# A two-layer gated transformer on one core: sharing three PSUM banks between probabilities and routing work, a DMA on another queue, wider slot-table entries, fewer drains

## Chip, core and metric

One core of a Trainium2 chip runs the whole program. The metric is the device time of one execution in microseconds (us), the median over runs. The profile shows one execution of its own.

## What is computed

Two layers work on x, 8 batches of 512 tokens of 256 features. Each adds a gated attention over a context and then a gated mixture of experts. The change lies in layer 1 almost alone:

```python
# layer 1 attention, 16 heads of 16
q = (xq @ Wq.T + bq).reshape(B, N, 16, 16).transpose(0, 2, 1, 3)      # k from xk, v from xv likewise
scores = jnp.einsum('bhnd,bhmd->bhnm', q, k) * 16 ** -0.5
out = jnp.einsum('bhnm,bhmd->bhnd', jax.nn.softmax(scores, axis=-1), v)
x = x + tanh(g_xattn[1]) * (out.transpose(0, 2, 1, 3).reshape(B, N, 256) @ Wo.T)
# layer 1 experts: 8 experts, hidden size 704, the best 2 for each of 4096 tokens
scores = jax.nn.softmax(xt @ Wg.T, axis=-1)
w, idx = jax.lax.top_k(scores, 2)
w = w / (w.sum(axis=-1, keepdims=True) + 1e-20)
h = silu(xt @ W1[e].T) * (xt @ W3[e].T);  y += w[e] * (h @ W2[e].T)   # for the two chosen e
```

The query and the routed rows xt are layer-normalised x. A kernel may order the work as it likes.

## The kernel before

The program is a chain of blocks; each block gives every engine its own instruction list, and at its end all engines meet. GpSimd ends each block with a drain. The order: constants, attention of layer 0, its routing, its experts (`moe_0`, 64 experts, ends at line 697's block), a small block that clears semaphores (`clear_counters`, line 63), the projections of layer 1 (`project_1`), the attention of layer 1 with the routing of its experts (`attention_1`, line 1266; the block's end is recorded on line 1286), and the experts of layer 1 (`experts_1`, block end on line 2074).

**Attention of layer 1.** Its unit is a group: one batch and four of the 16 heads, so 32 groups, four to a batch. A group is worked in four steps (b = 0 to 3, 128 rows each) of four heads (j). Software pipelining makes part k of the program do a step of several groups at once:

- TensorE computes the scores of group k (`maxima_scores`, L1646) into three PSUM banks in turn, and VectorE takes each row's maximum (`maximum`, L1866), negated.
- GpSimd splits the maxima into three bf16 parts (`cuts`, L1592 to L1602), TensorE turns them (`maxima_rows`, L1678), ScalarE copies them out (L1785), and a DMA issued by GpSimd (`spread`, L1584) writes them under the group's queries, once for each head. A score matmul then subtracts the maximum by itself.
- Eight steps later TensorE computes the same scores, transposed and with the maximum subtracted (`probability_scores`, L1656), into two more banks in turn. ScalarE takes the exponential (`probability`, L1792), and one step after that comes the product with V (`times_v`, L1665), which accumulates in bank O. Sums are copied out (L1807), turned (L1689, bank X) and divided (L1874, L1878).

**Pieces.** When the four groups of a batch are done, the rest of that batch's work is cut into 17 pieces, one for each later step: TensorE's pieces are 0, 1 (turn the attention, L1701), 2, 3 (output projection, L1714), 7, 8 (turn the normalised rows, L1726), 9 (router logits, L1734) and 14 (places in the experts' lists, L1747); ScalarE copies or exponentiates in 1, 2, 8, 9, 11; VectorE adds the residual (3, 4; L1892), takes statistics (4, 5), normalises (6, 7), and routes (10, 12 to 16). All pieces use one PSUM bank, E, so each of TensorE's pieces waits until the one before has been read. On ScalarE and VectorE a piece stands behind the second head of its step:

```python
for b in range(CT):
    for j in range(HG):
        if live[0]:
            maximum(k, w, b, j)
        if j == 1:
            for q, batch in piece(CT * w + b, n, done):
```

**Slot table.** Each token has two slots, places in the lists of its two experts. GpSimd writes the token's number (`scatter`, L1611 and L1619) into a table in HBM with entries of 4 bytes, eight indirect DMAs of 128 entries for each batch, three in part w = 3 and five in the next two; before the next batch's slots are written, VectorE waits for them. The table is first filled with a spare token's number (L1492). In `experts_1` SyncE loads 128 entries (L2132), GpSimd gathers the rows they name (L2156), TensorE, ScalarE and VectorE work one block of 128 rows (71 blocks), and GpSimd adds the result to the output by an indirect DMA (L2178).

**Queues.** SyncE issues, in order within part k: the routed rows' store (part w = 3, L1516), a quarter of an expert's weights (L1511), v of a later group (L1484), six loads of q and k (L1476, L1478), these after a wait for all probability scores of group k - 2; then in w = 0 the store of x, and in w = 1 the load of x of the next batch. GpSimd issues the spreading DMA and the scatters.

## Time and profile before

| | |
|---|---|
| runs | 1977.7, 1985.36, 1987.84 us; median 1985.36 |
| profiled execution | 1968.24 us; its span, first to last instruction, 1966.4 us |
| mean granted TensorE clock | 0.908 of full speed |
| TensorE busy | 1659.2 us (84%) |
| VectorE, ScalarE, GpSimd busy | 932.2, 691.4, 514.2 us |

Busy times are sums over the span; matmuls are pipelined and their ends are modelled, so a busy TensorE is not one at its peak. PE is TensorE, PEld its weight loads, DVE VectorE, ACT ScalarE, POOL GpSimd, SP SyncE; a q behind the name means the engine's instruction queue. "Idle before" names the one whose signal ended an idle time.

### The profile page before, as it was taken

What the parts mean: (1) busy time and instruction counts of PE and PEld (TensorE: products, weight loads), DVE (VectorE), ACT (ScalarE), POOL (GpSimd) and SP (SyncE); (2) the same over time, 40 slices, a digit from 0 to 9 for tenths busy, and PEclk for the clock granted to TensorE, in tenths of its full rate; (3) what the DMA queues carried; (4) which work ended last, traced back from release to release, by engine and by line L of the source; (5) the groups of instructions that cost most, each with busy time, mean ns of one, the idle gap of its engine ahead of it and who ended that gap; (6) DMA issues with size and microseconds to landing.
All of it is one profiled execution on the core that took longest, in us unless ns stands there. A gap on an engine that the chain in (4) does not pass through costs nothing. (4 is left out here: it accounts for less than half of the span.)

```text
span 1966.4 us, 28343 instructions
## 1 busy us (share of the span) xinstructions
PE 1659.2 (84%) x7445; PEld 970.7 (49%) x7446; DVE 932.2 (47%) x2261; ACT 691.4 (35%) x1411; POOL 514.2 (26%) x607
## 2 busy tenths in 40 slices
PE   7997559577639769998899899718999999999998
PEld 4665436355525422333333333315666666666665
DVE  3656778300017768777768686222223222232222
ACT  2221111133315526665556566402222222222222
POOL 0001100377740111112212221322323323233232
PEclk9998569889759969999999999958999999999999
DMA  3003230267758993458456564411112122121121
GB/s 134 32 22 155 99 97 0 66 157 164 158 127 247 314 235 78 94 133 122 117 109 130 105 127 96 127 17 25 31 29 33 30 30 32 27 33 30 30 32 25
DMA packets 166719, 179.51 MB, mean 91 GB/s; under 512 B 32257, under 2 KB 142242, under 8 KB 165634
## 3 DMA queue, kind: packets, MB, share of 16 engines
q1 hardware_dynamic: 138722, 143.69, 28.4%
q0 software_dynamic: 26944, 34.69, 10.8%
q8 instruction: 29, 0.48, 0.1%
q10 hardware_dynamic: 992, 0.40, 0.1%
q14 instruction: 32, 0.26, 0.1%
HBM read 113.42 MB, written 63.66 MB: 90 GB/s over the span
## 5 line engine op out<-in xcount | busy, mean ns | idle before, releaser
L1866 DVE TENSOR_REDUCE t_nm<-t_ps 128x1 f32<-128x512 f32 x512 | 322.9, 684 | 117.8 <-PE t_ps L1646 106.8
L2202 PE MATMUL d_ps<-W,d_xT 128*128 x1136 | 368.4, 467 | 1.2 <-ACT d_xT L2254 1.2
L1792 ACT ACTIVATE t_pr<-t_ps 128x512 f32<-128x512 f32 x512 | 281.5, 598 | 163.4 <-PE t_ps L1656 152.0
L2293 DVE SCALAR_TENSOR_TENSOR d_a<-d_th,d_ps 128x352 f32<-128x352 f32 x142 | 74.0, 521 | 462.5 <-ACT d_th L2263 359.0
L2202 PEld LDWEIGHTS d_ps<-W,d_xT 128*128 128x128 f32 x1136 | 205.5, 191 | 116.0 <-issue 26.2
L1656 PE MATMUL t_ps<-W 108*128 108x512 bf16 x512 | 201.6, 396 | 38.4 <-DMA W<-t_mT 25.0
L1646 PE MATMUL t_ps<-W 96*128 96x512 bf16 x512 | 206.4, 406 | 21.4 <-DMA W<-qk 18.8
L2241 PE MATMUL d_ps<-W,d_bT 128*128 (+1 forms) x852 | 213.9, 393 | 1.7 <-issue 0.8
L2156 POOL DMA_INDIRECT d_xg<-rows,d_idx x71 | 70.2, 988 | 415.1 <-DMA d_idx<-slots 365.5
L2241 PEld LDWEIGHTS d_ps<-W,d_bT 128*128 128x128 f32 (+1 forms) x852 | 150.1, 189 | 46.8 <-issue 29.4
L1665 PE MATMUL t_ps<-t_pr,t_va 128*32 128x512 f32 x1024 | 141.6, 627 | 0.0
L2178 POOL DMA_INDIRECT out<-d_y,d_idx x71 | 112.8, 1589 | 53.0 <-ACT d_y L2284 29.5
L1656 PEld LDWEIGHTS t_ps<-W 108*128 108x128 bf16 x512 | 50.0, 98 | 152.0 <-ACT t_pr L1792 106.2
L1646 PEld LDWEIGHTS t_ps<-W 96*128 96x128 bf16 x512 | 51.2, 100 | 113.4 <-DVE t_nm L1866 46.2
L794 POOL DMA_INDIRECT acc<-e_y,slots x64 | 92.0, 1438 | 27.1 <-issue 19.3
L2284 ACT ACTIVATE d_y<-d_ps,d_xg 128x256 f32<-128x256 f32 x71 | 33.7, 474 | 180.9 <-PE d_ps L2241 180.9
L784 POOL DMA_INDIRECT e_xg<-rows,slots x64 | 59.8, 934 | 113.6 <-DVE slots L941 94.3
L947 DVE SCALAR_TENSOR_TENSOR x<-e_ps,gate,x 128x256 f32<-128x256 f32 x32 | 13.6, 477 | 157.4 <-PE e_ps L823 157.4
L2263 ACT ACTIVATE d_th<-d_ps 128x352 f32<-128x352 f32 x71 | 33.0, 464 | 147.0 <-PE d_ps L2202 147.0
L2275 ACT ACTIVATE d_th<-d_ps 128x352 f32<-128x352 f32 x71 | 33.0, 464 | 138.7 <-PE d_ps L2202 138.7
L2298 DVE TENSOR_TENSOR d_b<-d_a,d_ps 128x352 f32<-128x352 f32 x142 | 73.9, 520 | 6.5
L1619 POOL DMA_INDIRECT slots<-f_src,f_dst x64 | 64.6, 1009 | 33.0 <-issue 19.0
(240 smaller groups left out, 2270.8 us busy)
## 6 DMA issues: line engine op xcount, KB each, us to landing
e_w<-in_w SPq DMA_DIRECT2D x128, 128.0 KB, 2.8
qk<-p_part SPq DMA_DIRECT2D x96, 128.0 KB, 3.2
W<-qk SPq DMA_DIRECT2D x64, 192.0 KB, 4.2
acc<-b_zero SPq DMA_DIRECT2D x8, 1024.0 KB, 10.7
p_acc<-acc SPq DMA_DIRECT2D x16, 512.0 KB, 5.6
v_heads<-p_v SPq DMA_DIRECT2D x8, 1024.0 KB, 5.3
W<-qk SPq DMA_DIRECT2D x64, 128.0 KB, 4.2
t_va<-v_heads SPq DMA_DIRECT2D x32, 256.0 KB, 5.2
```

Of the source, the lines that this page charges most:

```text
L794: pool.indirect_dma_start(m.acc[e % 2], bass.IndirectOffsetOnAxis(ap=m.slots0[:, e:e + 1], axis=0), y[u][:, :], None, compute_op=ALU.add). ...
L1646: pe.matmul(ps[:, turn(NBANK, g, x), :], qs[g][0:KS, j, b * P:(b + 1) * P], ks[g][0:KS, j, :], start=True, stop=True).then_inc(s_done, 1)
L1656: pe.matmul(ps[:, NBANK + turn(NPB, g, x), :], ks[g][0:KS + MR, j, b * P:(b + 1) * P], qs[g][0:KS + MR, j, :], start=True, stop=True).then ...
L1665: last = pe.matmul(ps[j * VW:(j + 1) * VW, O, :], va[g][:, b, j * VW:(j + 1) * VW], pr[:, (HG * b + j) % NPR, :], start=(b == 0), stop=(b ...
L1792: act.activation(pr[:, x % NPR, :], ps[:, NBANK + turn(NPB, g, x), :], ACT.Exp, scale=float(HD) ** -0.5)\
L1866: dve.tensor_reduce(nm[u][:, x:x + 1], ps[:, turn(NBANK, g, x), :], AX.X, ALU.max, negate=True)\
L2156: pool.indirect_dma_start(xg[g][:, :], None, m.rows1[:, :], bass.IndirectOffsetOnAxis(ap=idx[g][:, :], axis=0)).then_inc(x_in[g], 16)
L2178: pool.indirect_dma_start(m.sums, bass.IndirectOffsetOnAxis(ap=idx[gg][:, :], axis=0), y[gg][:, :], None, compute_op=ALU.add).then_inc(add ...
L2202: last = pe.matmul(ps[:, HB + 2 * half + w, 0:HH], xT[u][:, d, :], m.W[:, bass.ds(off + ((w * DT + d) * H2 + half * HH), HH)], start=(d == ...
L2241: last = pe.matmul(ps[:, YB, 0:D], bT[u][0:rows, f, :], m.W[0:rows, bass.ds(off2 + (2 * DT * H2 + f * D), D)], start=(f == 0), stop=(f == ...
L2293: dve.scalar_tensor_tensor(a[:, half, :], th[:, half, :], 1.0, ps[:, HB + 2 * half, 0:HH], ALU.add, ALU.mult)\
L2298: dve.tensor_tensor(b[u][:, half, :], a[:, half, :], ps[:, HB + 2 * half + 1, 0:HH], ALU.mult)\
```

## The change

- **Banks.** Bank E is gone. Probabilities have three banks, and a step takes five places in the turn over them: four for its heads and one for its piece, whether there is one or not. Each place waits for the last user of its bank: a probability matmul for the exponential of an earlier one, or for the reader of the piece that had the bank (`piece_read`); a piece for the exponential of the second head of its own step (`piece_bank_free`), and where there are no probabilities for earlier pieces' readers.
- **Order of pieces.** On ScalarE and VectorE a piece now stands ahead of its step's four heads. Slots (piece 15) come before gates (piece 16).
- **Spreading DMA.** SyncE issues it, behind weights, v and the rows' store and ahead of q and k.
- **Slot table.** An entry has 64 bytes (16 copies of the number). The filling value is made in the memory of expert 0's weights and stored contiguously, 2 MB; SyncE waits for it before part 8 loads weights there.
- **Drains.** The blocks of `moe_0`, `attention_1` and `experts_1` end without GpSimd's drain.

```diff
-        block = ctx.enter_context(nc.Block())
+        block = ctx.enter_context(nc.Block(no_gpsimd_drain=True))
...
-    NBANK, NPB = 3, 2
+    NBANK, NPB = 3, 3
...
-        spare = sb("f_spare", [P, 2, P], I32)
+        spare = m.W[:, 0:SLOTS // P * SLOT].bitcast(I32).rearrange("p (r s a) -> p r s a", r=SLOTS // P // P, a=SLOT)
-        src = sb("f_src", [P, CT], I32)
+        src = sb("f_src", [P, CT, SLOT], I32)
...
+        ROUND = CT * NB
+        def p_bank(s, j):
+            return NBANK + ((HG + 1) * s + j) % NPB
+        def bank_of(q):
+            return p_bank((q + 3 * CT) % ROUND, HG)
+        def turn_before(s, j):
+            at = (HG + 1) * s + j
+            for back in range(1, 2 * NPB):
+                step, place = divmod(at - back, HG + 1)
+                if p_bank(step % ROUND, place) == p_bank(s, j):
+                    return step, place
...
+            def spread(k, g):
+                sp.wait_ge(mT_out, k + 1)
+                apart(m, sp)
+                sp.dma_start(qs[g][KS:KS + MR, :, :],
+                             mT[KS:KS + MR, :].unsqueeze(1).to_broadcast([MR, HG, S])).then_inc(mT_spread, 16)
...
-            pool.iota(spare[:, :, :], pattern=[[0, 2], [1, P]], base=T, channel_multiplier=0).then_inc(made, 1)
+            pool.iota(spare, pattern=[[0, SLOTS // P // P], [1, P], [0, SLOT]], base=T, channel_multiplier=0).then_inc(made, 1)
...
+            def piece_read(s, n, done):
+                if s < 0:
+                    s, n, done = s + ROUND, n - 1, done[1:] + [False]
+                for q, b in piece(s, n, done):
+                    if q in (0, 1):
+                        pe.wait_ge(aT_out, 2 * b + q + 1)
+                    elif q in (2, 3):
+                        pe.wait_ge(x_done, 2 * b + q - 1)
...
+            def piece_bank_free(s, n, k, b, scores, done):
+                if scores:
+                    step, place = turn_before(s, HG)
+                    pe.wait_ge(p_done, STEPS * k + HG * b + place + 1)
+                    return
+                pe.wait_ge(p_done, STEPS * GROUPS)
...
-                at_least(pe, p_done, STEPS * k + before(NPB, g, x))
+                step, place = turn_before(s, j)
+                if place == HG:
+                    piece_read(step, n, done)
+                else:
+                    at_least(pe, p_done, STEPS * k + HG * (b - s + step) + place + 1)
...
                 for b in range(CT):
+                    for q, batch in piece(CT * w + b, n, done):
+                        if q == 3:
+                            added(batch, 0)
...
                     for j in range(HG):
                         if live[0]:
                             maximum(k, w, b, j)
-                        if j == 1:
-                            for q, batch in piece(CT * w + b, n, done):
```

What moves on SyncE, in part w = 1 of the loop: first the store of x of part w = 0, then the W3T load, the v load and the next loads of q and k (W<-qk). Before:

```order
L1531 ISA
L1532 ISA
L1532 DMA out<-f_x 128x4x256
L1511 ISA
L1511 DMA W<-in_W3T 128x2x704
L1484 ISA
L1484 DMA t_va<-v_heads 128x4x128
L1528 ISA
L1476 ISA
L1476 DMA W<-qk 48x2048
L1478 DMA W<-qk 48x2048
L1476 DMA W<-qk 32x2048
```

Now, from the same store on:

```order
L1565 ISA
L1565 DMA out<-f_x 128x4x256
L1533 ISA
L1533 DMA W<-in_W3T 128x2x704
L1506 ISA
L1506 DMA t_va<-v_heads 128x4x128
L1537 REGISTER_ALU
L1539 DMA W<-t_mT 12x4x512
L1561 REGISTER_ALU
L1498 ISA
L1498 DMA W<-qk 48x2048
L1500 DMA W<-qk 48x2048
```

The spreading DMA (W<-t_mT) with its wait stands between the v load and the loads of q and k.

On VectorE, the piece with gates (L1970 to L1979), then the one with slots (L1987 on), among the maxima (L1866) and the division (L1874, L1878), behind the choice of experts. Before:

```order
L1965 CAST f_chosen_bf<-f_chosen 128x32
L1866 TENSOR_REDUCE t_nm<-t_ps 128x1 x4
L1970 TENSOR_TENSOR f_wgt<-f_chosen,f_score 128x32
L1972 TENSOR_REDUCE f_wsum<-f_wgt 128x4
L1974 TENSOR_SCALAR f_wsum<-f_wsum 128x4
L1976 RECIPROCAL f_wrec<-f_wsum 128x4
L1979 SCALAR_TENSOR_TENSOR f_row<-f_wgt,half_gate,f_wrec 128x4x8
L1866 TENSOR_REDUCE t_nm<-t_ps 128x1 x2
L1874 RECIPROCAL t_rec<-t_ps 128x16
L1878 TENSOR_TENSOR f_att<-t_ps,t_rec 128x4x64
L1866 TENSOR_REDUCE t_nm<-t_ps 128x1 x2
L1987 TENSOR_TENSOR f_slot<-t_ps,next_slot 128x32
```

Now maxima are L1916, the division L1924 and L1928, slots L2037 to L2050:

```order
L2015 CAST f_chosen_bf<-f_chosen 128x32
L1916 TENSOR_REDUCE t_nm<-t_ps 128x1 x4
L2037 TENSOR_TENSOR f_slot<-t_ps,next_slot 128x32
L2040 TENSOR_TENSOR next_slot<-next_slot,t_ps 128x8
L2042 TENSOR_TENSOR f_both<-f_chosen,f_slot 128x32
L2044 TENSOR_REDUCE f_high<-f_both 128x4
L2045 TENSOR_REDUCE f_total<-f_both 128x4
L2049 CAST f_dst<-f_high 128x4
L2050 TENSOR_TENSOR f_dst<-f_total,f_high 128x4
L1916 TENSOR_REDUCE t_nm<-t_ps 128x1 x4
L1924 RECIPROCAL t_rec<-t_ps 128x16
L1928 TENSOR_TENSOR f_att<-t_ps,t_rec 128x4x64
```

Pieces no longer split a step's four maxima in two, and slots have gates' place.

On SyncE at the start of the attention stage, behind the first loads: filling the slot table (slots), two rows of zeros, and the next loads of q and k. Before:

```order
L1490 DMA f_wg<-in_WgT 128x2x8
L1492 DMA slots<-f_spare 128x256
L1494 DMA slots<-f_spare 1x128
L1496 DMA rows<-f_zero 128x264
L1497 DMA out<-f_zero 128x256
L1476 DMA W<-qk 48x2048
L1478 DMA W<-qk 48x2048
```

Now:

```order
L1512 DMA f_wg<-in_WgT 128x2x8
L1514 DMA slots<-W 128x4096
L1516 DMA slots<-W 1x2048
L1518 DMA rows<-f_zero 128x264
L1519 DMA out<-f_zero 128x256
L1539 DMA W<-t_mT 12x4x512 x2
L1498 DMA W<-qk 48x2048
```

The table's filling has 4096 columns instead of 256, and the first two spreading DMAs stand behind it.

## Rows read from the trace of the kernel before

**Rows 1.** Windows: busy us (x count) PE, PEld, DVE, ACT, POOL, clock, DMA share, GB/s.

```profile
721.00:1262.00 541.00, 499.54 (x2720) 180.30 (x2720) 392.54 (x890) 328.96 (x611) 112.97 (x259) 0.95 0.54 110
...
1340.00:1966.00 626.00, 615.95 (x2547) 420.48 (x2545) 175.80 (x426) 156.86 (x354) 179.11 (x138) 1.00 0.19 30
```

**Rows 2.** Waits, 795 to 1260 us: who waited for whom, total us, times, longest.

```profile
PEld t_ps L1656 <- ACT t_pr L1792: 91.2, 198, 1.3
...
PE t_ps L1656 <- DMA W<-t_mT: 25.0, 11, 5.0
```

**Rows 3.** Timeline, TensorE, a quiet step: start us, us, engine, line.

```profile
858.00 0.38 PE L1656 MATMUL t_ps<-W 108*128 108x512 bf16 x1
858.22 0.38 PE L1646 MATMUL t_ps<-W 96*128 96x512 bf16 x1
858.63 0.39 PE L1656 MATMUL t_ps<-W 108*128 108x512 bf16 x1
```

**Rows 4.** Timeline, TensorE, a step in which VectorE is late.

```profile
893.43 0.39 PE L1646 MATMUL t_ps<-W 96*128 96x512 bf16 x1 [0.24 <-DVE t_nm L1866]
```

**Rows 5.** Timeline, SyncE: first load of q at the end of a round.

```profile
821.76 0.32 SPq L1476 DMA_DIRECT2D W<-qk  x1
...
883.23 0.35 SPq L1476 DMA_DIRECT2D W<-qk  x1
...
1159.43 0.34 SPq L1476 DMA_DIRECT2D W<-qk  x1
```

**Rows 6.** Timeline, GpSimd and TensorE around the first long wait.

```profile
890.06 0.96 POOL L1619 DMA_INDIRECT slots<-f_src,f_dst  x1 [0.30 <-issue]
...
894.09 0.68 POOL L1584 DMA_DIRECT2D W<-t_mT  x1 [0.19 <-issue]
...
905.65 0.47 PE L1656 MATMUL t_ps<-W 108*128 108x512 bf16 x1 [4.95 <-DMA W<-t_mT]
...
906.34 0.63 PE L1656 MATMUL t_ps<-W 108*128 108x512 bf16 x1
```

**Rows 7.** DMA issues: the W3T load in 840 to 880, then in 795 to 1260 us.

```profile
W<-in_W3T SPq DMA_DIRECT2D x1, 704.0 KB, 5.6
...
W<-in_W3T SPq DMA_DIRECT2D x6, 704.0 KB, 13.0
```

**Rows 8.** End of the attention stage: timeline, then GpSimd's queue at the block's end.

```profile
1298.81 0.17 DVE L1999 CAST f_dst<-f_high 128x4 int32<-128x4 f32 x1 [5.62 <-DMA slots<-f_src,f_dst]
...
1309.79 0.96 POOL L1619 DMA_INDIRECT slots<-f_src,f_dst  x1 [0.31 <-issue]
...
L1286 POOLq COMPARE_BRANCH  x1: 46/46/46, 1319.2 to 1319.2; - x1
L1286 POOLq DRAIN  x1: 7909/7909/7909, 1319.4 to 1319.4; - x1
```

**Rows 9.** Drains at the ends of other blocks.

```profile
L697 POOLq DRAIN  x1: 6927/6927/6927, 568.4 to 568.4; - x1
...
L63 POOLq DRAIN  x1: 40/40/40, 576.1 to 576.1; - x1
...
L2074 POOLq DRAIN  x1: 6172/6172/6172, 1960.0 to 1960.0; - x1
...
L2074 SPq DRAIN  x1: 7/7/7, 1964.1 to 1964.1; - x1
```

**Rows 10.** Start of the attention stage: timeline of GpSimd, then TensorE.

```profile
721.64 1.13 POOL L1572 IOTA f_jb<- 128x568 f32 x1
...
731.95 0.21 POOL L1592 CAST t_n<-t_nm 128x16 bf16<-128x16 f32 x1 [8.71 <-DVE t_nm L1866]
...
740.73 0.63 PE L1656 MATMUL t_ps<-W 108*128 108x512 bf16 x1
```

**Rows 11.** DMA issues of the page: count, KB each, us to landing.

```profile
v_heads<-p_v SPq DMA_DIRECT2D x8, 1024.0 KB, 5.3
...
d_xg<-rows,d_idx POOLq DMA_INDIRECT x71, 2.8
```

More of the change, by code:

```diff
@@ L1424, in attention_1 @@
         row_out = sem("f_row_out")
-        block = ctx.enter_context(nc.Block())
+        block = ctx.enter_context(nc.Block(no_gpsimd_drain=True))
         LEAD = 3
@@ L1448, in lagged, with turn, before @@
             return -((b - lag) // CT), (b - lag) % CT
-        def turn(banks, g, x):
-            return (STEPS * g + x) % banks
-        def before(banks, g, x):
-            return 0 if g == 0 and x < STEPS * NB % banks else x - banks + 1
+        def turn(g, x):
+            return (STEPS * g + x) % NBANK
+        def before(g, x):
+            return 0 if g == 0 and x < STEPS * NB % NBANK else x - NBANK + 1
+        ROUND = CT * NB
[9 more added lines that the diff above has]
+                    return step, place
         def piece(s, n, done):
@@ L1525, in part @@
                     load_v((w + 1) % NB, n + (w + 1) // NB, (w + 1) % NB)
+                if w == 3 and done[2]:
+                    sp.wait_ge(row_done, n - 1)
+                    sp.dma_start(m.rows1[bass.ds((n - 2) * S, S), :].rearrange("(t p) n -> p t n", p=P), row[:, :, :])\
+                      .then_inc(row_out, 16)
+                if live[1]:
+                    spread(k - 1, (w - 1) % NB)
                 if live[2] and not (isinstance(k, int) and k + 2 >= GROUPS):
@@ L1746, in places @@
                     for k in range(min(j + 1, CT)):
-                        last = pe.matmul(ps[:, E, j * E1:(j + 1) * E1], tri[:, :] if k == j else ones[:, :],
+                        last = pe.matmul(ps[:, bank_of(14), j * E1:(j + 1) * E1], tri[:, :] if k == j else ones[:, :],
                                          chosen_bf[:, k, :], start=(k == 0), stop=(k == min(j, CT - 1)))
@@ L2003, in part @@
                 for b in range(CT):
+                    for q, batch in piece(CT * w + b, n, done):
+                        if q == 3:
+                            added(batch, 0)
+                        elif q == 4:
+                            added(batch, 1)
+                            statistics(batch, 0)
+                        elif q == 5:
+                            statistics(batch, 1)
+                            variances(batch)
+                        elif q in (6, 7):
+                            normalised(batch, q - 6)
+                        elif q == 10:
+                            shifted(batch)
+                        elif q == 12:
+                            scores(batch)
+                        elif q == 13:
+                            tops(batch)
+                        elif q == 14:
+                            choices(batch)
+                        elif q == 15:
+                            slotted(batch)
+                        elif q == 16:
+                            gates(batch)
                     for j in range(HG):
@@ L2079, in sem @@
             return counter(nc, m, ctx, name)
-        idx = [sb(f"d_idx{g}", [P, 1], I32) for g in range(NBUF)]
+        idx = [sb(f"d_idx{g}", [P, SLOT], I32) for g in range(NBUF)]
         xg = [sb(f"d_xg{g}", [P, ROW1]) for g in range(NBUF)]
@@ L2106, in experts_1 @@
         added = [sem(f"d_added{g}") for g in range(NBUF)]
-        block = ctx.enter_context(nc.Block())
+        block = ctx.enter_context(nc.Block(no_gpsimd_drain=True))
         def parts(eng, part):
```

140 lines of the change are left out of this document (56 added, 84 removed).

## The prediction

> **What bounds the kernel now.** I read the busy time by stretch first. The attention stage runs from 721 to 1262 us with TensorE busy 499.54 of 541 us, the expert stage from 1340 us to the end with 615.95 of 626 [rows 1]. Both are TensorE's, so I looked next for what holds TensorE inside the attention stage, since nearly all of the diff lies there. The waits say two things [rows 2]: its weight loads for the probability scores (line 1656) stood still 91.2 us behind ScalarE's exponentials, and its score matmuls 25.0 us, in 11 pieces, behind the small DMA that spreads the maxima (line 1584).
>
> The first wait is partly a shadow of the matmul before it, so I took one quiet step apart [rows 3]: matmuls start 0.22 us apart until the third probability matmul, which comes 0.41 us after its predecessor. With two banks it must wait until the first one's exponential has been taken. True loss: 0.41 - 0.22 = 0.19 us a step. VectorE holds TensorE too in some steps, where its own pieces stand between the maxima: there a score matmul waits 0.24 us for a maximum [rows 4].
>
> The second wait: SyncE starts a load of q and k when a group's probabilities are done, so its issues are a clock for the stage [rows 5]. The round of four groups from 821.76 to 883.23 took 61.47 us; the next four took 1159.43 - 883.23 = 276.20 us, or 30.3 us more than four quiet rounds. What differs is that the scatters into the slot table run in them. [Rows 6] show the first case: the last of three scatters is issued on GpSimd at 890.06, the spreading DMA at 894.09, and TensorE, which needs it, goes on at 905.65 after 4.95 us of waiting, its matmuls then taking 0.63 instead of 0.38 us (1.2 instead of 2.4 GHz). SyncE's own loads suffer with it: the W3T load lands in 5.6 us in the quiet stretch and in 13.0 us over the whole loop [rows 7]. So a scatter of 4-byte entries keeps DMAs of both queues waiting.
>
> Last, the end of the stage [rows 8]: VectorE waits 5.62 us for the scatters of the batch before before it may write new slots, the last scatter is issued at 1309.79 and waited for until 1319.2 (9.4 us), and then GpSimd's drain takes 7909 ns before anyone may begin the expert stage.
>
> **The change part by part** (gain positive, against the profiled execution: span 1966.4 us, time 1968.24).
>
> *Three probability banks.* At most 0.19 us in each of the 120 steps that have both kinds of scores (30 groups by four), 22.8 us. Where VectorE is the slower one nothing comes back; I count 12 of the 30 groups as such (the two with the longest pieces in each of six rounds), by the row of that kind [rows 4]. 18 x 4 x 0.19 = 13.7 us. The new order costs something: VectorE's and ScalarE's pieces now stand ahead of a step's maxima and exponentials instead of behind the second, and a long piece (the residual addition with two statistics) then delays the step's first maximum, for which the fourth score matmul waits. The nearest wait is 0.24 us [rows 4]; once in each of some six batches is under 2 us, I take 1. Net **13**, ends 0 (VectorE everywhere, or as many new waits as old ones) and 30 (the 91.2 us of rows 2 are a third real). The pieces' own bank waits are placed after P·V, when the exponential that they wait for is a step's length old; the matmul behind a piece's bank is the next step's third, 1.1 us later, and one piece is read in less by ScalarE. I cost both at nothing.
>
> *Spreading DMA on SyncE, 64-byte slots.* Both act on the excess, which I can't split from this trace. Excess 30.3 us in four rounds, and 3 for the part of a round after them: **33**. The lower end is 15, half of it; the upper is 25.0 us of waits, and after each of the 11 the seven matmuls left in the step at 0.63 - 0.38 = 0.25 us more [rows 2, 3, 6], 19 us: 44. What I rest the 33 on: without scatters in flight, loads on SyncE's own queue land in 5.6 us [rows 7]. A quiet group lasts 61.47 / 4 = 15.4 us; the load is issued at its start, the spreading DMA after the second of its four steps, some 7 us later, and its reader stands at the group's end, again some 7 us later. On SyncE's queue it passes the weight, the v load and the store of the routed rows, and is ahead of the q and k loads; these wait for the end of the group in any case, so nothing is queued behind its wait that could have gone earlier. GpSimd is rid of 0.68 us a group [rows 6] and gains a copy 16 times as wide once a batch, off the path. On what the queue choice itself is worth: SyncE's W3T load, which never was on GpSimd's queue, was late as well [rows 7], so another queue alone doesn't free the DMA. The Trainium skill (DMA: Bandwidth & Descriptors, Issuing engines are not separate DMA queues) says the same: DMAs of all issuers run on the same 16 engines, so only issue time is saved by moving one. By that rule alone the move is worth the issue time of 32 DMAs, off the path; the trace agrees as far as the W3T row goes.
>
> *End of the stage.* VectorE's 5.62 us vanish if scatters land like the gathers of this kernel, 2.8 us [rows 11]; the final one saves 9.4 - 2.8 = 6.6; the drain 7.9. **20**, and 8 if scatters stay slow. VectorE's slot step now precedes the gate step, about as much again as a margin; I leave it out.
>
> *The other two drains.* At the end GpSimd's drain began at 1960.0 and took 6.17 us; SyncE, which waits for the last addition, was through at 1964.1 [rows 9]: **2**, ends 0 and 2.2. In the first expert stage the drain takes 6927 ns, but the next block still ends in one, which took 40 ns right behind it [rows 9]. I expect the wait to move there: **0**, other end 6.9.
>
> *The slot table's filling.* It grows from 128 KB to 2 MB on SyncE's queue, and now the first spreading DMA stands behind it. The first probability matmul ran at 740.73 [rows 10], when the loads and stores ahead had just landed. 1 MB of the v heads lands in 5.3 us [rows 11], 193 GB/s, so 2 MB more take about 10 us, and they start where the matmul is due. One stall of **-9**, ends -4 (at twice that rate) and -19. GpSimd's iota for it has 4096 columns: by 1.13 us for 568 it takes 8.1 instead of 0.35 us, ahead of other constants, and GpSimd is next needed at 731.95 [rows 10], 8.7 us after its last constant: nothing, and 1 us if it is slower than that.
>
> *Slot loads of the last stage* move 64 bytes a partition instead of 4. GpSimd waits for them, TensorE doesn't (busy 615.95 of 626 us [rows 1]): nothing.
>
> **Sum:** 13 + 33 + 20 + 2 + 0 - 9 = 59 us, giving 1968.2 - 59 = 1909 for the profiled execution. That one stands 17 us under the median of the runs shown (1985.36), so for the median I say 1985 - 59 = **1926 us**.
>
> **The rivals.**
> *The first drain is gone too* (0.18): then 59 + 7 = 66, 1919. For it: nothing else in the trace shows why it took 6.9 us after all landed; against it: the 40 ns row.
> *64 bytes don't help* (0.13): a scatter of 64-byte entries holds the engines as the 4-byte one does. Then the spreading DMA escapes GpSimd's queue only, half of 33, and the end keeps its 12 us: 13 + 16 + 8 + 2 - 9 = 30, 1955. For it: the trace has no 64-byte scatter at all; against it: the gathers of 128 rows of 1056 bytes land in 2.8 us [rows 11], so it is not the count of 128, and it is the entries of 4 bytes that lie side by side in one table. The Trainium skill (DMA: Bandwidth & Descriptors, Specifications) speaks for it: below 512 bytes the engine does a read-modify-write, and 64 is below as 4 is; no row here shows a size between.
> *VectorE is the bound* (0.10): the new place of its pieces costs what the third bank gives, and some. 13 turns into -6: 40 in all, 1945. For it: the 0.60 us spacing of rows 4; against: the quiet step of rows 3 has slack.
> *The spreading DMA sticks behind SyncE's loads* (0.07), the one that ends slower. If W3T keeps landing 13.0 us after its issue [rows 7], about 1 us into a group of some 14, a spreading DMA issued behind it lands with it or later, at 1 + 13 = 14 us or later. Groups of 14 us leave little, and I price 2 us behind its reader; with 7 x 0.25 = 1.7 us of slow clock that is 3.7 us in each of 24 loaded groups, 89 us. The 33 are lost: 59 - 33 - 89 = -63, 2048. It decides from 26 / 24 = 1.1 us a group. Against it is the quiet 5.6 us.
>
> **How the numbers follow.** The forecast has 0.52. Ends of the unknown costs: all good 30 + 44 + 20 + 2 + 7 - 4 = 99, 1886; all poor but no rival 0 + 15 + 20 + 0 - 19 = 16, 1969. The range 1888 to 1960 takes in the first three rivals and leaves out the last and the worst sums. Faster by over 0.5% (10 us, about what a measurement of this kernel can tell from no change) is all but the last rival and a few poor sums: 0.90; within 0.5% 0.04; slower 0.06.
>
> **What would show it.** The third probability matmul 0.22 us behind its predecessor in a quiet step; score matmuls still waiting for VectorE; rounds of about 59 us all through; the waits for the spreading DMA near 0 but for one of about 9 us at 741; W3T landing near 6 us in the whole loop; VectorE's wait for scatters gone, under 4 us from the last scatter's issue to its end; no GpSimd drain at the end of the stage, and one of about 7 us in the small block behind the first expert stage. I am wrong if waits for the spreading DMA stay above 15 us in total, or if the waits on VectorE grow by more than 15 us.

## The result, and the profile of the changed kernel

| | before | changed |
|---|---|---|
| median of the runs compared, us | 1981.53 (1971.97 to 1987.84, 4 runs) | 1890.38 (1888.78 to 1895.45, 4 runs) |
| ratio, 95% interval | | 0.9548 [0.9502, 0.9595] |
| profiled execution, us (span) | 1968.24 (1966.4) | 1895.45 (1893.5) |
| first load of the attention stage | 715.09 | 722.28 |
| five rounds with pieces, first load of q to first load of q | 821.76 to 1159.43: 337.7 | 827.58 to 1135.06: 307.5 |
| first load of slot numbers (expert stage) | 1328.5 | 1266.3 |
| from there to the end | 637.9 | 627.2 |

The kernel is 91 us faster by the medians, 73 by the two profiled executions. The difference is in the pair itself: the profiled execution of before is faster than all four of the runs compared (1971.97 to 1987.84), and that of the changed kernel is the slowest of its four. The changed one's attention stage also begins 7.2 us later. Of these, 5.3 stand in the trace ahead of anything that the change touches (GpSimd issues the first expert stage's last addition at 564.92 before and at 570.25 now), and I leave the 7.2 out of what follows. From the stage's start on, the profiled pair differs by 80.1 us: 1.4 before the first round with pieces, 30.2 in five rounds, 37.8 between their end and the first load of slot numbers (169.1 against 131.2), and 10.7 in the expert stage.

Windows of the changed kernel, attention and expert stage (columns as in [rows 1]):

```profile
722.00:1225.00 503.00, 464.94 (x2720) 178.58 (x2720) 400.75 (x897) 320.43 (x612) 101.99 (x237) 0.97 0.50 125
1272.00:1893.00 621.00, 613.70 (x2556) 423.24 (x2554) 175.84 (x426) 157.02 (x355) 179.81 (x140) 0.99 0.20 31
```

The same 2720 matmuls, 503 instead of 541 us. The waits of TensorE in 795 to 1225 us, to be laid beside [rows 2], and the one for the spreading DMA in the whole stage:

```profile
PEld t_ps L1671 <- DVE t_nm L1916: 75.6, 124, 1.9
...
PEld t_ps L1714 <- ACT t_pr L1843: 7.6, 19, 1.0
```

```profile
PE t_ps L1714 <- DMA W<-t_mT: 0.8, 1, 0.8
```

The probability scores (now line 1714) no longer wait for exponentials: 7.6 us in place of 91.2. The spreading DMA costs 0.8 us once in place of 25.0. But the maxima's scores (line 1671) now wait 75.6 us behind VectorE in their weight loads, where it was 29.1 before in [rows 2]'s window: much of the wait has changed hands. In a quiet step the matmul that came 0.41 us after its predecessor in [rows 3] is 0.22 us behind it:

```profile
799.05 0.38 PE L1714 MATMUL t_ps<-W 108*128 108x512 bf16 x1
799.26 0.38 PE L1671 MATMUL t_ps<-W 96*128 96x512 bf16 x1
799.48 0.38 PE L1714 MATMUL t_ps<-W 108*128 108x512 bf16 x1
```

The fourth probability matmul of such a step was late before too, which the forecast didn't count. The two rows that follow [rows 3]:

```profile
858.86 0.38 PE L1646 MATMUL t_ps<-W 96*128 96x512 bf16 x1
859.12 0.39 PE L1656 MATMUL t_ps<-W 108*128 108x512 bf16 x1
```

It came 0.26 us behind its predecessor, and it comes 0.22 behind it now (799.92 - 799.70). By the first loads of q, a quiet group of four steps took 13.19 us before and takes 12.12 now: 0.27 us a step, where the forecast had 0.19.

DMA issues in 795 to 1225 us: W3T lands as in the quiet stretch of before ([rows 7], 5.6; there 13.0 over the loop).

```profile
W<-in_W3T SPq DMA_DIRECT2D x7, 704.0 KB, 5.5
...
slots<-f_src,f_dst POOLq DMA_INDIRECT x48, 4.4
```

End of the stage and the blocks' ends on the queues, beside [rows 8, 9]:

```profile
1262.78 0.96 POOL L1646 DMA_INDIRECT slots<-f_src,f_dst  x1 [0.30 <-issue]
1266.29 3.99 SPq L2181 DMA_DIRECT2D d_idx<-slots  x4
```

```profile
L63 POOLq DRAIN  x1: 6923/6923/6923, 574.5 to 574.5; - x1
...
L2123 SPq DRAIN  x1: 7/7/7, 1893.2 to 1893.2; - x1
```

From the last scatter's issue to the first load of the expert stage it is 3.5 us, with no drain between them; before, the drain alone took 7.9. The first expert stage's drain has moved to the small block behind it, 6923 ns at 574.5. At the end of the program nothing is left of it.

Last, the expert stage, where I expected nothing. The chain of work that ended last (followed back from the last instruction), in the middle of that stage (start us, us, what), of the kernel before and then of the changed one:

```profile
1414.52 3.75 DMA out<-d_y,d_idx
...
1419.17 1.98 DMA d_idx<-slots
...
1421.94 0.99 POOL d_xg L2156
...
1423.24 3.89 DMA out<-d_y,d_idx
```

```profile
1407.89 2.79 PE d_ps L2290 x12
1416.48 2.79 PE d_ps L2290 x12
```

Before, a block of 128 rows took 1423.24 - 1414.52 = 8.72 us, and the chain ran through DMAs: add a block's rows to the output, load the slot numbers of a later block into the buffer that this frees, gather its rows, and add again. Now it takes 1416.48 - 1407.89 = 8.59 us and the chain is TensorE. 71 blocks at 0.13 us make 9.2 of the 10.7 us.

### The profile page after: what moved, and what is told of

It reads as the page before. It is cut to its first block and busy times, and to the rows that moved or that the text cites. A ratio compares the mean times of both kernels' runs of the same rounds, so it can differ in the third digit from the quotient of the medians.

```text
span 1893.5 us, 28365 instructions
## 1 busy us (share of the span) xinstructions
PE 1621.7 (86%) x7445; PEld 972.9 (51%) x7446; DVE 935.4 (49%) x2261; ACT 682.0 (36%) x1411; POOL 497.8 (26%) x575
## 3 DMA queue, kind: packets, MB, share of 16 engines
q0 software_dynamic: 25920, 33.60, 10.7%
## 5 line engine op out<-in xcount | busy, mean ns | idle before, releaser
L1916 DVE TENSOR_REDUCE t_nm<-t_ps 128x1 f32<-128x512 f32 x512 | 317.4, 683 | 33.5 <-PE t_ps L1671 31.4
L1843 ACT ACTIVATE t_pr<-t_ps 128x512 f32<-128x512 f32 x512 | 269.6, 603 | 123.7 <-PE t_ps L1714 122.4
L2290 PE MATMUL d_ps<-W,d_bT 128*128 (+1 forms) x852 | 209.6, 388 | 0.7 <-DVE d_bT L2358 0.7
L1714 PE MATMUL t_ps<-W 108*128 108x512 bf16 x512 | 193.9, 383 | 4.8 <-DVE f_x L1942 1.8
L1723 PE MATMUL t_ps<-t_pr,t_va 128*32 128x512 f32 x1024 | 136.4, 605 | 0.1
L1618 POOL CAST t_n<-t_nm 128x16 bf16<-128x16 f32 x32 | 6.7, 210 | 342.1 <-DVE t_nm L1916 342.1
```

The source lines that it names most:

```text
L1714: pe.matmul(ps[:, p_bank(s, j), :], ks[g][0:KS + MR, j, b * P:(b + 1) * P], qs[g][0:KS + MR, j, :], start=True, stop=True).then_inc(z_done, 1)
L1723: last = pe.matmul(ps[j * VW:(j + 1) * VW, O, :], va[g][:, b, j * VW:(j + 1) * VW], pr[:, (HG * b + j) % NPR, :], start=(b == 0), stop=(b ...
L1843: act.activation(pr[:, x % NPR, :], ps[:, p_bank(s, j), :], ACT.Exp, scale=float(HD) ** -0.5)\
L1916: dve.tensor_reduce(nm[u][:, x:x + 1], ps[:, turn(g, x), :], AX.X, ALU.max, negate=True)\
L2290: last = pe.matmul(ps[:, YB, 0:D], bT[u][0:rows, f, :], m.W[0:rows, bass.ds(off2 + (2 * DT * H2 + f * D), D)], start=(f == 0), stop=(f == ...
```

## The experiments

Kernels that were measured side by side ran on the same chip and share the runs of the kernel before; where two are compared that weren't, I say so. Milestones are first loads of q, as in the table.

### What the 64-byte entries do, and what SyncE's queue does

Only the entry's width undone, in the changed kernel:

```
-SLOT = 16
+SLOT = 1
```

> The changed kernel with slot entries of 4 bytes instead of 64 (table 128 KB, one column scattered and loaded); spreading DMA on SyncE, three banks and missing drains kept. Theory W (the width of the entries is what freed both queues): W3T lands again in over 10 us where scatters run, rounds with pieces are 3 to 8 us longer than 61.5, the last scatter takes about 9 us instead of 2.1, and the load of slot numbers before each expert block takes 2.0 instead of 1.6 us, so that a block of experts takes 8.72 instead of 8.59 us. Sum: 25 to 33 in the rounds, 12 at the stage's end, 9 in the expert stage, 4 back for the smaller filling: 42 to 50 us more than the changed kernel, some 1932 to 1940. Theory Q (leaving GpSimd's queue is what did it): rounds stay at 61.5, waits for the spreading DMA stay under 3 us; only 12 + 9 - 4 = 17 us more, some 1907.

Measured 1952.06 us (1951.8 to 1956.78), ratio to before 0.9896 [0.9866, 0.9926]: 61 us above the next kernel, which ran on the same chip. Its rounds from 821.00 on took 61.0, 75.8, 68.7, 64.5 and 67.3 us; those of before 61.5, 75.6, 68.5, 64.6 and 67.6. So with 4-byte entries neither SyncE's queue nor the third bank takes anything off a round:

```profile
882.00 0.36 SPq L1498 DMA_DIRECT2D W<-qk  x1
...
957.81 0.37 SPq L1498 DMA_DIRECT2D W<-qk  x1
```

```profile
PE t_ps L1714 <- DMA W<-t_mT: 19.5, 6, 5.4
...
PEld t_ps L1714 <- DMA W<-t_mT: 13.2, 4, 5.7
```

```profile
1301.89 0.96 POOL L1646 DMA_INDIRECT slots<-f_src,f_dst  x1 [0.30 <-issue]
1312.44 3.94 SPq L2181 DMA_DIRECT2D d_idx<-slots  x4
```

Against the changed kernel's trace it loses 29.7 us in the rounds, 23.0 from there to the first load of slot numbers (154.2 against 131.2; 7 of it behind the last scatter), and 10.4 in the expert stage, where the loads take 2.0 us as before; it wins 4.0 at the stage's start. Sum 59.0. Theory W stands; its sum was 12 to 20 us short, in the stretch between rounds and expert stage.

Now the other half: the spreading DMA back on GpSimd, 64-byte entries kept.

```
             def part(k, n, w, live, done):
+                if live[1]:
+                    spread(k - 1, (w - 1) % NB)
```

> The changed kernel with the spreading DMA back on GpSimd's queue, at its old place; 64-byte entries, three banks and missing drains kept. Theory W: waits for the spreading DMA under 4 us in total, rounds of 61 to 62 us, 0 to 3 us more than the changed kernel. Theory Q: the spreading DMA is behind three scatters again; waits of 2 us or more in about 11 groups, 15 to 30 us more.

Measured 1890.74 us (1889.58 to 1892.96), no different from the changed kernel's 1890.38 (which was measured at another time). Rounds 61.0 to 61.9 us, no wait for the spreading DMA among its longer ones, and it lands in 2.3 us from GpSimd's queue. The move to SyncE is worth nothing once the scatters are 64 bytes wide. By the run before, where the move and the third bank together took nothing off a round, it is worth nothing there without that either.

```profile
W<-t_mT POOLq DMA_DIRECT2D x27, 48.0 KB, 2.3
```

And the width alone, in the kernel before:

> The kernel before with 64-byte slot entries alone (table, its filling, scatter, loads of slot numbers); spreading DMA on GpSimd, two banks, pieces behind the second head in their own bank, all drains. Theory W: this part alone brings back the excess of the rounds (30 us), the 13 us of scatter waits at the stage's end and 9 to 10 us of the expert stage, and costs 3 to 4 us of filling: 49 to 56 us less than the kernel before. Rival: the parts need one another (with two banks the rounds are held elsewhere): under 40 us less.

Measured 1919.56 us (1917.44 to 1924.81), ratio 0.963 [0.9571, 0.9688]; that is 77 us below the kernel before on the same chip, whose median was 1996.39. Its trace against that of before: 3.6 us more at the start, 26.4 less in the rounds (311.3), 22.4 less to the first load of slot numbers, 9.3 less in the expert stage: 54.5, as expected. The rest is the kernel before itself. On the four chips of these experiments its medians were 1975.12, 1996.39, 1996.95 and 2002.69 us, while kernels with wide entries and the rest of the change stood at 1890.74, 1890.72, 1891.08 and 1892.37 on three of them. So what 4-byte entries cost differs from one chip (or time) to the next: 61 us in one case and 77 in another. The kernels without them hardly differ. Why the cost differs was not looked into.

### Why narrow entries are slow

The payload of the scatter cut to 4 bytes, its distance kept at 64:

```
-dve.tensor_tensor(both[:, :, :], chosen[:, :, :], slot[:, :, :], ALU.mult)...
+dve.scalar_tensor_tensor(both[:, :, :], chosen[:, :, :], float(SLOT), slot[:, :, :], ALU.mult, ALU.mult)...
-pool.indirect_dma_start(m.slots1, ..., src[:, j, :], None)...
+pool.indirect_dma_start(m.slots1.rearrange("s (a o) -> (s a) o", o=1), ..., src[:, j, 0:1], None)...
```

> The changed kernel with entries 64 bytes apart as now, of which the scatter writes only the first 4 (the table is indexed as single numbers, VectorE multiplies the slot by 16 in an operation that is there anyway); filling and loads move 64 bytes as before. Theory N (neighbouring 4-byte entries, which several transfers write at once, get in each other's way): at 64 bytes' distance the small writes land as fast as the 64-byte ones, 2 to 6 us, rounds stay at 61 to 62 us, within 3 us of the changed kernel. Theory E (a write of 4 bytes is itself slow): as with 4-byte slots, landing of the last scatter near 9 us, rounds of 64 to 76 us, 30 us in the rounds and 15 to 20 at the stage's end: 45 to 50 us more than the changed kernel.

Measured 1890.72 us, scatters landing after 4.1 us in the median, every round within 0.2 us of the changed kernel's. A write of 4 bytes is not slow by itself. Entries of 16 and of 8 bytes:

> The changed kernel with entries of 16 bytes (4 numbers): four share what was one entry, the filling shrinks from 2 MB to 512 KB. Theory N: four neighbours still meet, so part of the delay comes back: rounds 1 to 4 us longer than 61.5, 10 to 30 us more than the changed kernel. Theory E with a size limit at or below 16 bytes: nothing comes back, and the smaller filling gives 2 to 4 us. In both the loads of slot numbers before each expert block tell at which size they need 1.6 instead of 2.0 us.

> The changed kernel with entries of 8 bytes (2 numbers, 256 KB to fill). With 4 bytes rounds were 3 to 14 us longer and block loads took 2.0 us; with 16 bytes both were as good as with 64. Theory T1 (it needs neighbours to share something wider than 8 bytes): most of the delay is back, rounds with pieces of 63 us or more, 25 us or more above the changed kernel. Theory T2 (only single 4-byte numbers are slow): as with 16 bytes, within 4 us of the changed kernel, and block loads of 1.6 us.

Measured 1891.08 and 1892.37 us, rounds of 61.0 to 62.2 us in both, block loads of 1.6 and 1.7 us. The landing of a scatter grows a little (5.0 us at 16 bytes, 4.0 at 64), and with 8 bytes GpSimd waits 10.8 us in two places for old scatters, beside 3.3 at 64; TensorE isn't reached by it. So what hurts are 4-byte entries side by side: the same 4 bytes 64 apart are harmless, and so are 8-byte entries without a gap. My theory N is right in that neighbours matter and wrong in its size: I had expected part of the delay back at 16 bytes. Two writers that meet in one 8-byte word would fit all five widths and distances, but no run looks inside; that stays open. The Trainium skill (DMA: Bandwidth & Descriptors, Specifications) has a read-modify-write below 512 bytes; the runs at 8, 16 and 64 bytes show that such writes can be slow or harmless, so by that limit alone the two can't be told apart.

### The third bank and the place of the pieces

Everything of the change on the kernel before, but for the bank, the pieces' place and the order of slots and gates. The banks of this kernel beside those of the changed one:

```
-    NBANK, NPB = 3, 3
+    NBANK, NPB = 3, 2
-        O, X = NBANK + NPB, NBANK + NPB + 1
+        O, X, E = NBANK + NPB, NBANK + NPB + 1, NBANK + NPB + 2
```

> The kernel before with everything of the change but the third bank and the new place of the pieces: 64-byte entries, spreading DMA on SyncE, three blocks without GpSimd's drain; pieces behind the second head again, in their own bank. Theory B (as on record): quiet steps at 13.2 us a group of three matmuls more, waits on ScalarE's exponentials back, 13 us more than the changed kernel, and 10 to 16 by the traces (546.4 - 502.0 us from first load to last product with v, less the 30 of excess). Theory V (VectorE bounds the rounds with pieces and its pieces' new place eats what the bank gives): 0 to 5 us more, with rounds with pieces at 61 us or less.

Measured 1907.77 us (1905.35 to 1909.67), 17 above the kernel with the spreading DMA on GpSimd, which ran on the same chip. By the traces 4.6 us of it lie before the first round with pieces, 3.8 in the five rounds (311.3 against 307.5) and 11.1 between them and the expert stage (142.3 against 131.2). The wait for exponentials in 795 to 1225 us is that of before again ([rows 2]), and the one for maxima is near it (33.9 beside 29.1):

```profile
PEld t_ps L1660 <- ACT t_pr L1796: 91.2, 198, 1.3
PEld t_ps L1650 <- DVE t_nm L1870: 33.9, 69, 0.8
PE t_ps L1650 <- DVE t_nm L1870: 3.1, 12, 0.4
```

and in the changed kernel:

```profile
PE t_ps L1671 <- DVE t_nm L1916: 21.3, 39, 1.4
```

The third bank takes 91.2 - 7.6 = 83.6 us of the weight loads' waits for exponentials away, and half come back behind VectorE, 75.6 - 33.9 = 41.7 us. Weight loads overlap matmuls, so these are not time lost one for one; the matmuls themselves wait 21.3 us for maxima now and 3.1 with two banks. In the five rounds 3.8 us of the gain are left, 0.8 a round. The bank pays where VectorE has room, as in quiet groups (12.1 us instead of 13.2). Both theories were right in part, each in its own stretch.

The 11.1 us behind the rounds come in three parts. Up to the last maximum it is 0.8 us, and from there to the last probability matmul, where no maxima are left, 4.5 (87.2 against 92.4 us behind the last round's end). The remaining 5.8 come after the last probability matmul, most of them in the last batch's pieces. With the one bank E, the second half of a piece pair waited until the first had been read; over three banks both halves follow one another. With two banks, then with three:

```profile
1240.10 3.78 PE L1718 MATMUL t_ps<-f_wo,f_attT 128*128 128x256 f32 x8 [0.69 <-ACT f_attT L1814]
1244.72 3.71 PE L1718 MATMUL t_ps<-f_wo,f_attT 128*128 128x256 f32 x8 [0.84 <-DVE f_x L1896]
```

```profile
1230.23 5.77 PE L1767 MATMUL t_ps<-f_wo,f_attT 128*128 128x256 f32 x16
```

About 1 us of the 5.8 is VectorE's slots, which stand ahead of the gates in the changed kernel and behind them here. Another part is TensorE's clock. With two banks TensorE was busy 19.7 of 24.1 us behind the last maximum (1200.9 to 1225.0), and then its granted clock was 0.50 (1.2 GHz) up to 1234.4; with three it was busy 22.3 of 25.2 us (1197.4 to 1222.6), and the clock stayed at 1.00 up to 1224.8. The last 16 products with V took 3.64 and 2.21 us. No run separates these parts from one another.

Does the pieces' new place ahead of the heads cost anything? All of the changed kernel, but VectorE's and ScalarE's pieces behind the second head:

```
                     for j in range(HG):
                         if live[0]:
                             maximum(k, w, b, j)
+                        if j == 1:
+                            for q, batch in piece(CT * w + b, n, done): ...
```

> The changed kernel with VectorE's and ScalarE's pieces of finished batches back behind the second head of a step, where they stood before; third bank and all else kept. Theory P (VectorE is full in rounds with pieces, 88 per cent busy, whatever the order): rounds of 61 to 62 us as now, within 3 us. Rival R (the new place makes the score matmuls wait, 98 instead of 54 us of waits on VectorE's maxima): rounds of 59 to 60.5 us, 5 to 12 us less than the changed kernel. Against both: if the pieces' later reading holds banks up, new waits of the probability matmuls and a few us more.

Measured 1934.58 us (1931.61 to 1939.17): 44 us *slower* than the changed kernel, ratio to before 0.9644 [0.9603, 0.9685]. Rounds take 66.6 to 70.2 us. This was my widest miss: I had named new waits of the probability matmuls, but at a few us. In the trace they can be read off one step:

```profile
893.02 1.29 DVE L1917 TENSOR_REDUCE t_nm<-t_ps 128x1 f32<-128x512 f32 x2 [3.05 <-PE t_ps L1671]
...
894.23 0.74 DVE L1943 SCALAR_TENSOR_TENSOR f_x<-t_ps,gate,f_xc 128x512 f32<-128x512 f32 x1
...
895.03 0.39 PE L1714 MATMUL t_ps<-W 108*128 108x512 bf16 x1 [1.17 <-DVE f_x L1943]
```

and off the sums over the stage:

```profile
PEld t_ps L1714 <- DVE f_x L1943: 25.4, 14, 2.2
...
PEld t_ps L1714 <- ACT f_hT L1861: 22.4, 14, 1.9
```

A piece's product now lies in a bank that a probability score of the next step wants. The residual addition (line 1943) reads it out, but stands behind two maxima, so TensorE waits 1.17 us for that addition; the same with ScalarE's copies of the turned rows. In the changed kernel the first of these waits is 7.9 us and the second 1.5 over the same stage. With a bank of its own a piece may be read late; in a shared bank the reader has to come first. The new place is not an expense beside the bank but the condition for it.

Then VectorE's load itself, on top of a candidate kernel (below): GpSimd normalises the rows instead.

```
+                        for j in range(CT):
+                            pool.tensor_scalar(row[:, j, 0:D], x3[:, j, :], mv[:, j, 0:1], rstd[:, j:j + 1], ...)
```

> As the candidate before, and GpSimd subtracts the mean and scales by the deviation (four tiles of 128x256 a batch) in place of VectorE, but for the last batch. Theory V (VectorE bounds the rounds with pieces): 1.46 us of VectorE go in each of seven rounds, rounds of about 60 instead of 61.5 us, 7 to 10 us less than the candidate. Rival 1: GpSimd takes over 1.5 us a tile, the turned rows come late and TensorE waits for them: 0 to 10 us more. Rival 2: GpSimd's tiles slow VectorE down beside them; its maxima take over 0.70 us instead of 0.683.

Measured 1884.66 us against the candidate's 1882.60: nothing gained. VectorE gave up 10.1 us, GpSimd took 1213 ns a tile in place of VectorE's 407, VectorE's maxima stayed at 683 ns, and the rounds at 61.0 to 62.0 us. TensorE's matmuls wait 21.1 us for maxima in 820 to 1200 us, beside the candidate's 21.4.

```profile
L1659 POOL TENSOR_SCALAR f_row<-f_x,f_mv,f_rstd 128x256 f32<-128x256 f32 x28 | 33.8, 1213 | 2.0 <-POOL f_rstd L1653 2.0
```

So VectorE's total doesn't set a round. TensorE's own work does, mostly: one round of the changed kernel, beside four quiet groups of it:

```profile
1012.08:1073.57 61.49, 57.53 (x354) 23.12 (x350) 50.20 (x120) 40.31 (x78) 13.39 (x30) 1.00 0.52 134
763.83:812.45 48.62, 48.48 (x292) 16.63 (x296) 41.33 (x71) 37.43 (x73) 4.29 (x20) 1.00 0.47 102
```

The pieces put 62 matmuls on TensorE, and the round is longer by 12.9 us, of which TensorE is busy 9.1. Nearly all of the rest, 3.8 us, is waiting for VectorE's maxima in seven steps of the round. These steps are those with the addition and the statistics (0.2 to 0.8 us), with the routing's softmax, the choice of experts and the slots (0.2 to 0.5), and with the gates behind a division (1.1); none is a step that normalises. That fits with the run, which moved the normalising alone. Moving one of the others was not tried.

### The drains

At the end of all three blocks:

```
-        block = ctx.enter_context(nc.Block(no_gpsimd_drain=True))
+        block = ctx.enter_context(nc.Block())
```

> The changed kernel with GpSimd's drain restored at the end of all three blocks (first expert stage, attention stage, last expert stage). Theory D: the attention stage's end gets its drain of 7 to 8 us back in front of the last stage, the last drain costs 2 us, the first nothing, since it only moves from the next block's end: 9 to 10 us more, some 1900. Rival: the drains hide behind something else, or the last stage's first loads wait for nothing that the drain held: under 4 us more.

Measured 1898.87 us (1896.96 to 1900.47), 8.1 above the kernel with the spreading DMA on GpSimd, which ran on the same chip. On its queues:

```profile
L697 POOLq DRAIN  x1: 6927/6927/6927, 568.6 to 568.6; - x1
...
L63 POOLq DRAIN  x1: 40/40/40, 576.3 to 576.3; - x1
...
L1288 POOLq DRAIN  x1: 5294/5294/5294, 1259.4 to 1259.4; - x1
...
L2123 POOLq DRAIN  x1: 6167/6167/6167, 1888.8 to 1888.8; - x1
```

The attention stage's drain lasted 5.3 us here, and the stretch from the last round to the expert stage is 4.4 us longer than the changed kernel's (135.6 against 131.2). The last drain cost 2.0 of its 6.2 us (the last stage took 629.2 us against 627.2), the first nothing. Then the one that the change doesn't touch:

```
-    with nc.Block() as block:
+    with nc.Block(no_gpsimd_drain=True) as block:
```

> The changed kernel with the drain also left out in the small block that clears the counters behind the first expert stage, where the 6.9 us went. Theory M (GpSimd owes this drain once after its indirect DMAs, at the next block that has one): it moves to the end of the projection block, where GpSimd is through 29 us before the others and hides it: 6 to 7 us less than the changed kernel. Rival: what follows the small block waits for something else as long, 0 to 2 us less.

Measured 1885.63 us (1884.93 to 1887.78), 5.1 and 5.5 below the two kernels that ran on the same chip and differ from the changed one in the entries alone. The drain is now in the projection block, 8453 ns from 684.3 us on, and the other engines reach that block's end at 712.7:

```profile
L974 POOLq DRAIN  x1: 8453/8453/8453, 684.3 to 684.3; - x1
```

That block had a drain of its own before, of 1.9 us, so some 6.6 of the 8.5 us are the ones that moved.

### A candidate that beats both

Entries of 16 bytes, no drain behind the clearing, and the filling issued late:

```
-SLOT = 16
+SLOT = 4
...
-    with nc.Block() as block:
+    with nc.Block(no_gpsimd_drain=True) as block:
...
+                if isinstance(n, int) and n == 0 and w == 1:
+                    sp.wait_ge(made, 1)
+                    sp.dma_start(m.slots1[0:SLOTS, :]...)
```

> A candidate: the changed kernel with 16-byte entries (512 KB to fill instead of 2 MB), the filling issued behind the first spreading DMA instead of in front of it, and no drain in the block that clears the counters. If the filling's price is its DMA ahead of the first spreading and its iota, 2 to 4 us come back beside the 5 us of the drain: 6 to 9 us less than the changed kernel, some 1883. Rival: the stage's start is bound by the chain from the first maxima, and only the drain's 5 us show.

Measured 1882.60 us (1880.38 to 1886.34), ratio 0.944 [0.9383, 0.9496]: the fastest here, 8 us below the changed kernel and 3 below the last one (both were measured at other times, so the 3 are not to be relied on). By the traces only 1.5 us come back at the stage's start (103.8 against 105.3 us to the first round with pieces). The rows there show why the filling gives little: GpSimd's numbering, which makes the filling value, and VectorE's four copies of the selection rows. In turn the kernel before, the one with 4-byte entries (first experiment), the changed one and the candidate:

```profile
716.26 0.35 POOL L1560 IOTA f_spare<- 128x256 int32 x1
...
716.29 5.24 DVE L1857 COPY W<-t_pick 32x2048 bf16<-32x2048 bf16 x4 [1.01 <-POOL t_pick L1557]
```

```profile
720.91 1.20 POOL L1593 IOTA W<- 128x256 int32 x1
720.94 6.10 DVE L1907 COPY W<-t_pick 32x2048 bf16<-32x2048 bf16 x4 [1.02 <-POOL t_pick L1590]
```

```profile
723.45 4.40 POOL L1593 IOTA W<- 128x4096 int32 x1
...
723.48 9.29 DVE L1907 COPY W<-t_pick 32x2048 bf16<-32x2048 bf16 x4 [1.02 <-POOL t_pick L1590]
...
733.55 3.60 PE L1671 MATMUL t_ps<-W 96*128 96x512 bf16 x6 [3.29 <-DVE t_nm L1916]
```

```profile
715.62 3.12 POOL L1594 IOTA W<- 128x1024 int32 x1
...
715.65 8.16 DVE L1908 COPY W<-t_pick 32x2048 bf16<-32x2048 bf16 x4 [1.02 <-POOL t_pick L1591]
```

The copies take 5.24 us before and 9.29 us beside GpSimd's 4.40 us of numbering; the first maxima are late by it and TensorE waits 3.29 us. In all four kernels the copies take as long as the numbering and 4.9 to 5.0 us more (5.24 - 0.35, 6.10 - 1.20, 9.29 - 4.40, 8.16 - 3.12): by these sums the numbering and the copies don't overlap. (GpSimd's short operations behind the numbering run beside the copies in all four; what they cost is part of the 4.9 and not separated.) And the candidate's numbering, with 1024 columns instead of 4096, still takes 3.12 us, so little comes back. The Trainium skill (SBUF — State Buffer, 🔬 SBUF: two separate sides) says that VectorE and GpSimd share one pair of ports as an exclusive lock: an instruction of VectorE in a two-port mode, or one of GpSimd, holds it to its end, and the other waits. The trace agrees by these four sums; whether these copies run in such a mode wasn't tested here.

## Why the prediction came out as it did

The direction and the range were right: 1926 us with 1888 to 1960, measured 1890.4. That is 2.4 us above the range's lower end, so the range held narrowly, and the gain was sized too small: put at 59 us, it is 91 by the medians and 80 from the stage's start on in the profiled pair. Step by step:

**Three probability banks, 13 us: 17 measured** (19.5 in the traces). The reading of the quiet step was right for the third matmul, 0.41 to 0.22 us, but missed the fourth: a quiet step gives 0.27 us and not 0.19. Where I put the gain was wrong: I counted 18 of 30 groups, mostly in the rounds, and these give 3.8 us. The larger part, 11.1 us, comes behind the last round: 4.5 where groups have probability scores but no maxima, and 5.8 behind them, in the last products and the last batch's pieces, for which the forecast had no term. So the nearness of 13 to 17 is in part luck. The cost of the pieces' place, 1 us, was the wrong question: without that place the change loses 44 us.

**Spreading DMA on SyncE and 64-byte entries, 33 us: 30 measured**, all of it the entries'. The forecast said that it couldn't split the two, and the sum didn't need it; but the reason given, that loads on SyncE's queue land fast without scatters, speaks for the scatters and not for the queue, and should have been followed to its end. The rule of the Trainium skill that is weighed there (DMA: Bandwidth & Descriptors, Issuing engines are not separate DMA queues), that another issuer saves issue time only, agrees with what the runs show: 0.

**End of the stage, 20 us: more.** Scatter waits and drain behind the last scatter are about 7 + 5 us; but the stretch from the end of the rounds to the expert stage became 37.8 us shorter, by the runs 23.0 for the entries, 11.1 for the bank and 4.4 for the drain (38.5 in sum). I had priced two of VectorE's and GpSimd's waits there and only 3 us for delays that go on after the last full round.

**The other two drains, 2 and 0: right**, 2.0 and 0, and the drain moved as said. The rival that the first is gone too fell.

**The slot table's filling, -9: -4.0**, for another reason. I put it on 2 MB of DMA ahead of the first spreading DMA, which waits 0.8 us, and costed GpSimd's numbering at nothing because GpSimd isn't needed for 8.7 us after it. The numbering took 4.40 us and not the 8.1 of my estimate, well within that cover. But the cover was GpSimd's own time; what the numbering ran into was VectorE beside it.

**Slot loads of the last stage, nothing: 10.4 us.** This is the step that failed outright. "GpSimd waits for them, TensorE doesn't" was argued from TensorE being busy 615.95 of 626 us [rows 1]. Those 10 us of idle time, and the chain of the page, which went through the adding DMA and the loads, were there to be read: a loop of two DMAs 0.13 us longer than TensorE's block.

**The rivals.** That 64 bytes don't help is refuted by every run. That VectorE is the bound holds in part for the rounds: the waits of the weight loads on it grew by 46.5 us over the kernel before (75.6 - 29.1), by 41.7 over the same kernel with two banks. I had written that more than 15 would prove me wrong, and rounds of 59 us, another sign that I named, didn't come either (61.0 to 62.2). On the bank in the rounds I was wrong by these signs; the total came out in spite of it, since the new waits took the place of 83.6 us of old ones and outside the rounds the bank pays. The spreading DMA never stuck behind SyncE's loads. Terms with their measured sizes, 19.5 for the bank, 59.0 for the entries and 6.4 for the drains, make 84.9. The 3.8 us of the bank in the rounds are counted twice there, since with narrow entries the rounds are as long with it as without, and 81.1 remain beside the 80.1 of the pair.

## What to carry to other kernels

When a small transfer holds other queues back, look at the distance and width of what it writes before moving anything to another queue: doubling the entry to 8 bytes would have done nearly all of it here. A buffer that several users take in turns needs its reader first in line on the reading engine; judge such an edit and its reordering as one. And TensorE at 98% is not proof that it is the bound: if the chain runs through a loop of DMAs, the last 2% may be that loop, repeated in every block.

## What the hardware showed that I had not expected

- A table of 4-byte entries side by side, written by indirect DMAs of 128 entries, costs 61 us or more in this kernel (by the traces 53 where it is written, 10 where it is loaded, less 4 of filling); 8 bytes side by side cost none of it. Written 4 bytes at a time, 64 apart, it costs none either. The price of the first differs: medians of the kernel before from 1975 to 2003 us, beside 1890.7 to 1892.4 for the wide ones.
- Loading 128 adjacent entries of 4 bytes, one to a partition, takes 2.0 us; with 8 to 64 bytes each it takes 1.6 to 1.7 us, though it moves more.
- GpSimd's drain after indirect DMAs takes 5.3 to 7.9 us, once, at the next block that has one (8.5 in the projection block, where one of 1.9 stood anyway); a second right behind it takes 40 ns. It can be put where GpSimd idles.
- A numbering on GpSimd and four bf16 copies on VectorE don't overlap by their durations: in four kernels, with numberings of 0.35, 1.20, 3.12 and 4.40 us, the copies take 4.9 to 5.0 us more than the numbering.
